# Eight of 48 probability blocks of a batch transposed by VectorE, GpSimd and DMA

## The edit

Blocks 16, 17, 24, 25, 32, 33, 40 and 41 of a batch are no longer transposed on TensorE. VectorE transposes each within its 32x32 squares, and the 16 squares of a pair of blocks are then put in place in the ring, eight by copies of GpSimd and eight by DMA; the squares lie meanwhile in the tile of the attention's output rows. GpSimd also normalises the next batch's rows, in place of VectorE. The adjacency matrix is loaded a batch earlier, two of GpSimd's steps on it stand between its moves, the two PSUM banks alternate over the blocks that are left, and the step lists and VectorE's 11 copied blocks are set anew. The products are issued at the end of a step.

```diff
+        blocked, moved, hopped = sem("a_blocked"), sem("a_moved"), sem("a_hopped")
-        DVE_UNITS = [2, 11, 14, 17, 20, 22, 28, 29, 35, 41, 46]
+        DVE_UNITS = [1, 6, 12, 14, 19, 22, 28, 30, 35, 38, 47]
+        HOP_UNITS = [16, 17, 24, 25, 32, 33, 40, 41]
+        PAIRS = len(HOP_UNITS) // 2
+        APART = HOP_UNITS[1] - HOP_UNITS[0]
+        HOP_LAG = 3
+        HB = 32
+        TURNS = [(i, (i + d) % HG) for d in (0, 1, 2, 3) for i in range(HG)]
+        MOVES, HOPS = TURNS[:8], TURNS[8:]
...
+        def by_hop(u):
+            return u % UN in HOP_UNITS
...
+        def same_bank_before(u):
+
+            return [v for v in range(u - 6, u) if not by_hop(v)][-2]
+
+        def bank_of_transposes(u):
+            return (transposed(u) - 1) % 2
+
+        turned = x1_sb[:, :, :].rearrange("p r d -> p (r d)")[:, 0:2 * N].rearrange("p (u n) -> p u n", u=2)
+
+        def turned_blocks(parts, block):
+
+            return turned[parts, :, :].rearrange("p u (k q) -> p u k q", k=R)[:, :, :, cols(block, HB)]
+
+        def probs_t_blocks(u, parts, block):
+
+            return probs_t[parts, u % RING:u % RING + APART + 1:APART, :, cols(block, HB)]
...
-        QK_STEPS = {1: [0, 1, 2, 3, 4, 5], 2: [6, 7, 8, 9, 13, 14], 0: [20, 21, 26, 29, 31, 34]}
-        OUT_STEPS = [5, 6, 7, 8]
-        STATS_STEPS, AGGR_STEPS = [0, 2, 5, 8], [4, 8, 9, 9]
-        Z_STEPS = [11, 12, 12, 13]
+        QK_STEPS = {1: [0, 1, 2, 3, 4, 5], 2: [6, 9, 10, 11, 12, 13], 0: [21, 22, 24, 28, 31, 33]}
+        OUT_STEPS = [5, 6, 8, 9]
+        STATS_STEPS, AGGR_STEPS = [0, 0, 0, 0], [3, 10, 10, 10]
+        Z_STEPS = [12, 13, 14, 14]
         HT_STEPS = [17, 18, 19]
-        V_STEPS = [22, 23, 24, 33, 34, 36, 38, 39, 41, 42, 44, 46]
+        V_STEPS = [22, 25, 27, 30, 34, 36, 38, 39, 41, 42, 44, 46]
...
+            def hop_pair(b, k):
+
+                u = HOP_UNITS[2 * k]
+                sp.wait_ge(blocked, (b * PAIRS + k) * 2 + 2)
+                sp.sem_inc(settled_sp, 1)
+                sp.wait_ge(pv_mm, b * G * R + u // HG - 2)
+                for b_in, b_out in HOPS:
+                    sp.dma_start(probs_t_blocks(u, cols(b_out, HB), b_in),
+                                 turned_blocks(cols(b_in, HB), b_out)).then_inc(hopped, 16)
...
-                if nxt:
-                    sp.wait_ge(neg_ready, b + 1)
-                    sp.sem_inc(settled_sp, 1)
-                    sp.dma_start(adj_raw[:, :, :], adj_v[c]).then_inc(adj_in, 16)
...
+                    hop_pair(b, 0)
+                    hop_pair(b, 1)
...
+                    hop_pair(b, 2)
                 if nxt:
                     sp.wait_ge(scores_mm, b * UN + R * HG)
                     sp.sem_inc(settled_sp, 1)
                     stack_group(c, 1 - par, 0)
+                if cur:
+                    hop_pair(b, PAIRS - 1)
+                if nxt and c < NB - 1:
+                    sp.wait_ge(neg_ready, c + 1)
+                    sp.sem_inc(settled_sp, 1)
+                    sp.dma_start(adj_raw[:, :, :], adj_v[c + 1]).then_inc(adj_in, 16)
...
+                if first:
+                    pool.wait_ge(z_ready, c * R + R)
+                else:
+                    pool.wait_ge(rstd_ready, c + 1)
+                    pool.wait_ge(ht_mm, c * C)
+                    for r in range(R):
+                        pool.sem_inc(settled_pool, 1)
+                        pool.tensor_scalar(z[:, r], x_norm[:, r], mean_var[:, r, 0:1], rstd[:, r:r + 1],
+                                           ALU.subtract, ALU.mult).then_inc(z_ready, 1)
...
+            def scale_adj(c):
+                pool.wait_ge(moved, ((c - 1) * PAIRS + 1) * len(MOVES))
                 pool.wait_ge(neg_steps, c * 2 + 1)
                 pool.sem_inc(settled_pool, 1)
                 pool.tensor_scalar(adj_raw[:, :, :], adj_raw[:, :, :], neg_beta[:, 0:1], 0.0,
                                    ALU.mult, ALU.add).then_inc(neg_steps, 1)
+
+            def join_adj(c, par):
+                pool.wait_ge(moved, ((c - 1) * PAIRS + 2) * len(MOVES))
                 pool.wait_ge(neg_steps, c * 2 + 2)
                 pool.tensor_tensor(neg_adj[par][:, :, :], neg_adj[par][:, :, :], adj_raw[:, :, :], ALU.add
                                    ).then_inc(neg_ready, 1)
+
+            def move_pair(b, k, nxt):
+
+                u = HOP_UNITS[2 * k]
+                pool.wait_ge(blocked, (b * PAIRS + k) * 2 + 2)
+                pool.sem_inc(settled_pool, 1)
+                pool.wait_ge(pv_mm, b * G * R + u // HG - 2)
+                pool.sem_inc(settled_pool, 1)
+                if k == 0 and nxt:
+                    pool.wait_ge(neg_steps, (b + 1) * 2 + 1)
+                elif k == 0:
+                    pool.wait_ge(rstd_ready, NB + 1)
+                elif k == 1 and nxt:
+                    pool.wait_ge(neg_steps, (b + 1) * 2 + 2)
+                elif k == 2 and nxt:
+                    pool.wait_ge(neg_ready, b + 2)
+                for n, (b_in, b_out) in enumerate(MOVES):
+                    pool.wait_ge(moved, (b * PAIRS + k) * len(MOVES) + n)
+                    pool.tensor_copy(probs_t_blocks(u, cols(b_out, HB), b_in),
+                                     turned_blocks(cols(b_in, HB), b_out)).then_inc(moved, 1)
 
             def body(b, par, prev, cur, nxt):
                 if prev and not cur:
@@ -413,6 +505,12 @@
                     prepare(b + 1, 1 - par, False)
                 elif cur:
                     inverse_deviation(NB)
+                for k in range(PAIRS) if cur else ():
+                    move_pair(b, k, nxt)
+                    if nxt and k == 0:
+                        scale_adj(b + 1)
+                    elif nxt and k == 1:
+                        join_adj(b + 1, 1 - par)
...
-                    if (u >= 0 and cur) or (u < 0 and prev):
+                    if not by_hop(u) and ((u >= 0 and cur) or (u < 0 and prev)):
                         pe.wait_ge(exp_done, b * UN + u + 1)
-                        if u >= 2 or prev:
-                            if by_dve(u - 2):
-                                pe.wait_ge(pt_by_dve, b * DVE_MOVES + dve_moved(u - 2))
+                        if transposed(u) > 2 or prev:
+                            if by_dve(same_bank_before(u)):
+                                pe.wait_ge(pt_by_dve, b * DVE_MOVES + dve_moved(same_bank_before(u)))
                             else:
-                                pe.wait_ge(pt_by_act, b * ACT_MOVES + act_moved(u - 2))
+                                pe.wait_ge(pt_by_act, b * ACT_MOVES + act_moved(same_bank_before(u)))
                         for k in range(R):
-                            last = nc.tensor.transpose(ps_probs_t[u % 2][:, cols(k)],
+                            last = nc.tensor.transpose(ps_probs_t[bank_of_transposes(u)][:, cols(k)],
                                                        probs[:, u % 4, cols(k)], ident[:, :])
                         last.then_inc(pt_mm, 1)
...
+                            if by_hop(HG * g):
+                                pe.wait_ge(moved, (b * PAIRS + pairs_hopped(HG * g + HG - 1)) * len(MOVES))
+                                pe.wait_ge(hopped, (b * PAIRS + pairs_hopped(HG * g + HG - 1)) * len(HOPS) * 16)
...
-                    if not by_dve(u) and ((u >= 0 and cur) or (u < 0 and prev)):
-                        act.wait_ge(pt_mm, b * UN + u + 1)
+                    if not by_dve(u) and not by_hop(u) and ((u >= 0 and cur) or (u < 0 and prev)):
+                        act.wait_ge(pt_mm, b * TRANSPOSED + transposed(u))
                         if u // HG >= 3 or prev:
                             act.wait_ge(pv_mm, b * G * R + u // HG - 2)
-                        act.activation(probs_t[:, u % RING, :, :], ps_probs_t[u % 2][:, :].rearrange(
+                        act.activation(probs_t[:, u % RING, :, :], ps_probs_t[bank_of_transposes(u)][:, :].rearrange(
                             "p (k q) -> p k q", k=R), ACT.Copy).then_inc(pt_by_act, 1)
...
+                            dve.wait_ge(moved, b * PAIRS * len(MOVES))
+                            dve.wait_ge(hopped, b * PAIRS * len(HOPS) * 16)
                         nc.vector.tensor_tensor(
                             x1_sb[:, r].rearrange("p (h d) -> p h d", d=HD),
                             ps_mm[(OUT_BANK if cur else LAST_OUT_BANK)[r]][:, 0:D].rearrange("p (h d) -> p h d", d=HD),
@@ -809,8 +912,6 @@
                         for r in range(R):
                             if n == AGGR_STEPS[r]:
                                 aggregate(c, r)
-                            if n == Z_STEPS[r]:
-                                normalise(c, r)
...
+                    u = n - HOP_LAG
+                    if cur and u >= 0 and by_hop(u):
+                        k, half = divmod(HOP_UNITS.index(u), 2)
+                        if half == 0:
+                            if k == 0:
+                                dve.wait_ge(x1_free, b * R * 16 + R * 16)
```

(63 more changed lines are left out.)

## What the kernel has to compute

```python
h = jnp.maximum(_layernorm(x), 0.0)
q, k, v = heads(h @ Wq + bq), heads(h @ Wk + bk), heads(h @ Wv + bv)
scores = einsum('bhqd,bhkd->bhqk', q, k) / sqrt(HD)
adj_e = adj[:, None, :, :]
scores = where(adj_e > 0, scores + beta * adj_e, -9e15)
probs = softmax(scores, axis=-1)
x = x + einsum('bhqk,bhkd->bqhd', probs, v).reshape(x.shape)
```

## Where the time went without the edit

| what | value |
|---|---|
| median of 3 runs | 2337.28 us (2337.05 to 2337.42) |
| the profiled execution: own time / span | 2337.03 us / 2335.2 us |
| busy share of the span: TensorE / VectorE / ScalarE / GpSimd | 99% / 78% / 65% / 43% |
| granted TensorE clock, mean | 0.998 |
| VectorE waiting for scores of TensorE, 300 to 900 us | 93.3 us |
| stacking transfers of 128 KB, issue to landing | 2.6 us |
| transfers of 32 KB in the convolution, issue to landing | 2.0 us |

### One profiled run, no edit

One profiled execution on the slowest core, in us unless ns is written; L12 is line 12 of the kernel. 1 busy time (PEld: TensorE's weight loads), 2 busy tenths in 40 slices (PEclk: granted clock), 3 DMA queues, 4 the chain that ended last, 5 costly groups with the idle time before them and its releaser, 6 DMA issues.

```text
span 2335.2 us, 55151 instructions
## 1 busy us (share of the span) xinstructions
PE 2305.9 (99%) x19258; PEld 2120.7 (91%) x19258; DVE 1811.3 (78%) x4502; ACT 1510.3 (65%) x3431; POOL 996.6 (43%) x1055
## 2 busy tenths in 40 slices
PE   9999999999999999998999999999999999999998
PEld 7888888888888888887999999999999999999998
DVE  6777787777777887777778778687787786877867
ACT  5889999888899998887434444444444444444443
POOL 3222333123223322230446555555574655655655
PEclk9999999999999999999999999999999999999999
DMA  7456656655566566563313021121120211202101
GB/s 202 105 143 157 168 150 151 150 135 128 139 159 168 148 152 152 135 151 91 109 28 85 9 63 49 33 58 37 39 73 8 77 37 30 83 12 59 53 15 34
DMA packets 228145, 220.41 MB, mean 94 GB/s; under 512 B 122912, under 2 KB 168480, under 8 KB 227872
## 3 DMA queue, kind: packets, MB, share of 16 engines
q1 hardware_dynamic: 226272, 215.64, 36.6%
q10 hardware_dynamic: 1600, 1.25, 0.3%
HBM read 78.39 MB, written 25.17 MB: 44 GB/s over the span
## 4 chain that ended last, share of the span: by engine, by line
PE 48%; DVE 3%; issue 1%; DMA 0%; POOL 0%; DVEq 0%; SPq 0%; POOLq 0%
PE b_ps_rows L1266 13%; PE b_ps_mixed L1266 12%; PE b_ps_mixed L1298 12%; PE ps_scores_or_u L39 8%; PE b_ps_t L1242 1%; PE b_ps_t L1279 1%; PE ps_scores_or_u L1256 1%; DVE x_or_mixed L1544 1%; DVE z_or_y L1579 1%; DVE b_bn_m L1551 1%; DMA z_or_y<-in_L_gnn_Wr_dram 0%; DVE h_lo L1473 0%; DVE h_lo L1469 0%; DVE b_mv_m L1556 0%; PE b_ps_mixed L1228 0%
## 5 line engine op out<-in xcount | busy, mean ns | idle before, releaser
L683 ACT ACTIVATE probs_or_u<-probs_or_u,a_neg_max 128x512 f32<-128x512 f32 x768 | 554.6, 724 | 54.4 <-DVE a_neg_max L851 41.4
L522 PE MATMUL a_ps_probs_t<-ident,probs_or_u 128*128 128x128 f32 x3072 | 461.9, 273 | 3.7 <-ACT a_probs_t L676 2.0
L522 PEld LDWEIGHTS a_ps_probs_t<-ident,probs_or_u 128*128 128x128 f32 x3072 | 370.1, 140 | 87.0 <-issue 16.6
L676 ACT ACTIVATE a_probs_t<-a_ps_probs_t 128x512 f32<-128x512 f32 x592 | 351.1, 593 | 66.2 <-PE a_ps_probs_t L522 65.9
L1171 POOL TENSOR_TENSOR b_rows<-b_full,b_rows 128x384 fp32r<-128x384 f32 x256 | 267.8, 1049 | 229.1 <-ACT b_rows L1365 229.1
L1365 ACT ACTIVATE b_rows<-b_full 128x384 fp32r<-128x384 f32 x256 | 134.2, 524 | 325.1 <-DVE b_full L1520 324.6
L511 PE MATMUL ps_scores_or_u<-a_stack 128*128 128x512 f32 x764 | 335.1, 439 | 1.4 <-DVE a_neg_max L851 1.2
L851 DVE CUSTOM_DVE_ANT_0 probs_or_u<-ps_scores_or_u,neg_adj_or_x 128x512 f32<-128x512 f32 x384 | 261.2, 686 | 90.9 <-PE ps_scores_or_u L511 79.6
L851 DVE CUSTOM_DVE_ANT_0 probs_or_u<-ps_scores_or_u,a_neg_adj_odd 128x512 f32<-128x512 f32 x384 | 261.0, 686 | 81.9 <-PE ps_scores_or_u L511 80.2
L410 POOL TENSOR_TENSOR x_or_mixed<-x_or_mixed,x_res_or_z 128x384 f32<-128x384 f32 x60 | 61.0, 1017 | 452.5 <-DVE x_or_mixed L800 452.5
L1298 PE MATMUL b_ps_mixed<-b_rows,b_at 128*128 128x384 f32 x1152 | 241.8, 340 | 0.0
(11 more groups left out here) (170 smaller groups left out, 5932.7 us busy)
## 6 DMA issues: line engine op xcount, KB each, us to landing
a_stack<-qk_or_adj SPq DMA_DIRECT2D x752, 128.0 KB, 2.6
adj_or_delta<-in_adj_dram SPq DMA_DIRECT2D x16, 1024.0 KB, 9.5
qk_or_adj<-in_adj_dram SPq DMA_DIRECT2D x16, 1024.0 KB, 5.5
x_res_or_z<-in_x_dram SPq DMA_DIRECT2D x16, 768.0 KB, 5.3
x_dram<-x_or_mixed SPq DMA_DIRECT2D x64, 192.0 KB, 2.5
probs_or_u<-adj_or_delta SPq DMA_DIRECT2D x384, 32.0 KB, 2.0
out_dram<-z_or_y SPq DMA_DIRECT2D x64, 192.0 KB, 2.2
x_or_own<-in_x_dram SPq DMA_DIRECT2D x15, 768.0 KB, 6.7
```

The costliest lines, as they stand in the source:

```text
L522: last = nc.tensor.transpose(ps_probs_t[u % 2][:, cols(k)], probs[:, u % 4, cols(k)], ident[:, :])
L676: act.activation(probs_t[:, u % RING, :, :], ps_probs_t[u % 2][:, :].rearrange("p (k q) -> p k q", k=R), ACT.Copy).then_inc(pt_by_act, 1)
L683: act.activation(probs[:, n % 4, :], probs[:, n % 4, :], ACT.Exp, scale=-1.0, bias=neg_max[:, n:n + 1], accum_out=row_sum[:, par, r, h:h + ...
```

## Timing with the edit

Slower: a run takes 9.9% more time than it did.

| kernel | median us | range of runs | ratio to before (95% interval) |
|---|---|---|---|
| before | 2337.35 | 2337.05 to 2339.82 | |
| changed | 2570.18 | 2561.39 to 2573.22 | 1.0987 (1.0959 to 1.1016) |

The account below looks back on a forecast made before the run. The prediction took TensorE to bound the attention phase: 77 us gained from transpositions leaving it, less some 7 us of TensorE waiting on VectorE, took 2337.35 us to a forecast of 2268 us, range 2256 to 2306 us.

Parts of the forecast that it names:

- both ways: Attention: GpSimd's moves and the DMA transfers should both reach the product within about seven steps, 9 us, after a pair's second transposition.
- the batch of 62 us that I forecast: Attention: a batch of 48 blocks, 66.7 us before, would take about 61.9 us with TensorE still the bound.
- 0.150 us each ... 77 us over 16 batches: Attention, TensorE: 32 transpositions a batch leave it, 4.8 us a batch, the whole of what can be gained.
- VectorE at 91%: Attention: VectorE, gaining 8 transpositions and losing four normalisations, goes from 52.7 to 56.4 us a batch, 79% to 91% busy.
- The price of a transposition: Attention, VectorE: each of 8 added transpositions a batch estimated at 701 ns, as the same operation takes in the convolution.
- The way to a slower kernel that I named: Attention: late moves or transfers at each of 64 pairs, 2 us each, cost 128 us against 77, ending at 2388 us.
- a slower kernel 9%: Whole kernel: chance 0.09 of slower by over 0.2%, against 0.87 for faster by over 0.2% and 0.04 for within 0.2%.

## Review

### Why the prediction was wrong

I forecast 2268 us, a gain of 3%; the kernel took 2570 us, 10% slower. The main cause is SyncE's issue queue. It issues one transfer at a time, some 0.6 to 0.7 us each, in program order. The change added 32 transfers a batch, eight for each pair of blocks, to the 48 stacking transfers that lay q and k out for the scores, and two of the four pairs stood behind a stacking group of 16. TensorE waited 165.9 us in all for the squares that these transfers bring. With the 32 transfers left out and the rest of the change kept the kernel took 2326.4 us, 244 us less. With all 32 kept and the same stacking bytes in 12 issues a batch in place of 48 (the stacked rows are then not those that the scores want) it took 2376.4 us: 194 of the 233 us hang on the stacking's issues.

- "From the second blocked transposition of a pair to the product that reads it there are about seven steps, 9 us, which both ways should make." This step failed, for the transfers' half. I priced a transfer by its landing, 2.0 us, which was right, and left out its issue. At the first pair of a batch of the changed kernel the distance was 6.5 us (541.8 to 548.25); the eight issues alone took 5.2 us, so with the landing they needed 7.2, and they began 5 us late, behind the stacking. TensorE waited 5.41 us there, 3.27 us at the fourth pair, which also stands behind a stacking group, and 0.78 and 1.11 us at the two between. I never summed SyncE's queue, though its rows stood in the trace: 16 stacking transfers in 11.2 to 11.9 us. For the changed batch the sum is 3 x 11.5 for the stacking, 4 x 5.2 for the pairs and 3.6 for the rest, 59 us, against the batch of 62 us that I forecast. In the 81 us that a batch then took, the queue had room; what was late was late by its place in the order and, at the two pairs between, by its own eight issues.
- "0.150 us each ... 77 us over 16 batches." The gain was mis-sized. With the blocks transposed by nobody, and the rest of the change kept, the kernel took 2310.9 us, so only 26 us were to be had. I had divided a group's busy time by its count, but matmuls overlap: in the kernel before, four transpositions are busy for 0.60 us while the next score starts 0.35 us after the first of them (400.77 to 401.12), and 0.35 us gives 45 us. This timeline of TensorE in the kernel before shows it (start us, length us):

```profile
400.44 0.50 PE L511 MATMUL ps_scores_or_u<-a_stack 128*128 128x512 f32 x1
400.77 0.60 PE L522 MATMUL a_ps_probs_t<-ident,probs_or_u 128*128 128x128 f32 x4
401.12 0.48 PE L511 MATMUL ps_scores_or_u<-a_stack 128*128 128x512 f32 x1
401.44 0.60 PE L522 MATMUL a_ps_probs_t<-ident,probs_or_u 128*128 128x128 f32 x4
```

  The Trainium skill ("Trainium Kernel Development and Optimization", section "Performance Expectations") says that matmul busy time is a bad metric for how close a kernel is to roofline, because matmuls are pipelined. The trace agrees that they overlap, with 0.60 against 0.35 us. Of the other 19 us some 15 were lost as TensorE, with less to do, began to wait for ScalarE's copies out of PSUM and for VectorE's mask step: it was idle for 9 of 600 us, where it had been for 0.6. The last 4 us stay open.
- For VectorE at 91%, with GpSimd at its 32 moves, I allowed 7 us of TensorE waiting. With both at their new work and no transfers the kernel took 2326.4 us, 15.5 us above the kernel in which nobody transposes. The size was off by 8.5 us, and how the 15.5 us divide between the two engines was not tried; this kernel, which leaves half of the squares unmoved, was still faster than the one before. The price of a transposition (701 ns estimated, 708 measured) and of a move (0.5 us estimated; eight took 3.58 us) held.
- The way to a slower kernel that I named, late transfers at each of the 64 pairs, is what happened: 60 pairs waited, 2.8 us each on average, where I had put 2. It ended far above the 2388 us that I gave it, because the gain was 26 us and not 77 and because the clock fell as well. I gave a slower kernel 9% because I had not asked who issues them.
- A loss that I had not named follows the waits: TensorE's granted clock falls. It was 0.94 during the wait of 5.41 us at the first pair, and 0.59 in the 3.3 us after it (the value after POOL's):

```profile
553.60:556.90 3.30, 3.23 (x65) 3.07 (x65) 1.06 (x2) 0.00 (x0) 0.00 (x0) 0.59 0.03 5
```

  There the 64 products that otherwise take 1.96 us took 3.23. From 100 to 1310 us of the changed kernel the clock was 0.94 on average, where the attention before had 1.00; with levels of 1.2 and 2.4 GHz that is, as an estimate, 12% of the stretch at the lower one. The mean clock over the whole run, 0.973, stands for 69 us at full speed, and 0.996 in the kernel that kept one of the eight transfers of a pair stands for 9. Of the 207 us between the two profiled executions at most 60 are clock, then. More waiting on the squares (165.9 against 27.7 us) and on the stacking (14.3 us) makes 152. Together that is 212 us, in which a low clock during a wait would be counted twice.

Two more kernels go with this cause. With the same transfers in an order that puts the pairs between parts of the stacking the kernel took 2494.8 us: 75 us less, but I had expected 2330 to 2430 us, and much of the wait moved to the stacking (75.4 us, beside 50.4 on the squares). With all 16 squares of a pair moved by GpSimd and none by DMA it took 2413.4 us, held by GpSimd (85.4 us). So the account of the loss is: 26 us of gain, 15.5 us given back to VectorE and GpSimd, and some 244 us, the fall of the clock included, to the transfers through SyncE. Whether another issuing engine could carry them was not tried.

The Trainium skill (same page, section "Key Constraints") states that transfers from different queues share the same DMA engines, and that issuing from several engines only saves the sequencer's issue time. No run here issues the squares from a second engine. The issue time is the very thing that ran short here: 0.61 us for each transfer of a pair in the trace. The DMA engines were busy for 55% of the time from 300 to 500 us. They were full while SyncE issued the stacking ahead of the late pair (1.02 from 535 to 548 us), but the transfers of that batch's pairs still landed within 1.9 to 2.6 us.

### What to carry to other kernels

Treat an engine that issues transfers as an engine: sum its issue rows for one round of the loop, compare the sum with the round that you forecast, and read what stands ahead of a new transfer in program order. A transfer's latency starts at its issue, so a deadline has to hold the issues ahead of it, its own, and the landing. Take the gain of removing pipelined work from start-to-start times, not from busy time divided by count, and even that as an upper bound: 45 us by that measure, 26 us in the run.

### What the runs showed of the hardware

- An issue on SyncE took 585 to 670 ns for 32 KB from 32 partitions in the batches read. From 300 to 900 us the medians were 611 ns for 32 KB and 602 ns for 128 KB in the changed kernel, and 604 ns for 512 KB in the one with a quarter of the stacking issues: the number of transfers counts there, not their bytes. Single issues took up to 2.1 us.
- GpSimd normalises a row tile of 128x384 in 1,650 ns, where VectorE took 478. It copies 32x256 elements in 394 ns.
- TensorE's mean granted clock was 0.973 and 0.980 in the two kernels whose longest waits were 7.3 and 5.9 us, and 0.997 and 0.998 in two that waited 38.7 and 85.4 us on their squares in pieces of at most 2.4 us. One wait by itself does not tell: in the changed kernel the 64 products took 1.96 us after a wait of 3.24 us and 3.20 us after one of 3.25.
